# Scores of a tile moved into the next tile's slot, behind its k projections and an attention output, with the last transposes of q

**Trace summary.** One profiled execution on the slowest core, in us unless ns is written; L12 is line 12 of the kernel. 1 busy time (PEld: TensorE's weight loads), 2 busy tenths in 40 slices (PEclk: granted clock), 3 DMA queues, 4 the chain that ended last, 5 costly groups with the idle time before them and its releaser, 6 DMA issues.

```text
span 556.4 us, 11511 instructions; the slowest of 8 cores (551.5 to 556.4 us)
## 1 busy us (share of the span) xinstructions
PE 512.2 (92%) x4015; PEld 364.8 (66%) x4015; DVE 389.2 (70%) x880; ACT 316.5 (57%) x688; POOL 291.2 (52%) x438
## 2 busy tenths in 40 slices
PE   8699999999779999999999999999999999989886
PEld 5356765766557667667676676676766766767566
DVE  3344556658577788687787887887877878768734
ACT  2444655454444666657656666565575665655653
POOL 2421433225485574864846846657448566383510
PEclk9889999999898999999999999999999999899999
DMA  8940000020000200032001120030200300000000
GB/s 225 223 150 2 2 1 2 11 67 2 0 1 1 68 11 1 1 114 77 1 2 48 67 78 2 0 110 6 77 2 1 114 3 0 2 1 1 5 1 10
DMA packets 15291, 20.72 MB, mean 37 GB/s; under 512 B 1408, under 2 KB 11908, under 8 KB 14468
## 3 DMA queue, kind: packets, MB, share of 16 engines
q1 hardware_dynamic: 15236, 20.00, 12.0%
HBM read 19.82 MB, written 0.18 MB: 36 GB/s over the span
## 4 chain that ended last, share of the span: by engine, by line
PE 33%; POOL 27%; DVE 20%; issue 11%; ACT 3%; SPq 2%; DMA 1%; DVEq 0%; POOLq 0%
POOL T L416 10%; POOL T L409 10%; DVE NML L1120 4%; PE bank L566 4%; PE bank L673 4%; DVE RSL L1128 4%; DVE T L1097 4%; PE bank L651 3%; PE bank L758 3%; PE bank L718 3%; PE bank L575 3%; ACT PR L922 3%; PE bank L590 2%; DVE SS L1104 2%; DVE T L1096 2%
## 5 line engine op out<-in xcount | busy, mean ns | idle before, releaser
L409 POOL TENSOR_TENSOR T<-T 128x512 f32<-128x512 f32 x72 | 91.9, 1276 | 22.4 <-DVE T L1097 20.9
L440 POOL TENSOR_TENSOR PL<-PL,RIL 128x512 f32<-128x512 f32 x36 | 37.5, 1043 | 115.4 <-DVE RIL L1131 115.4
L416 POOL TENSOR_TENSOR T<-T,RN 128x512 f32<-128x512 f32 x72 | 74.9, 1052 | 6.5
L701 PEld LDWEIGHTS bank<-YS,WU 128*128 128x128 f32 x576 | 69.6, 192 | 7.7 <-issue 7.7
L701 PE MATMUL bank<-YS,WU 128*128 128x128 f32 (+1 forms) x576 | 72.2, 274 | 0.0
L651 PE MATMUL bank<-ident,T 128*128 128x128 f32 x288 | 45.7, 289 | 26.0 <-POOL T L416 18.7
L468 POOL TENSOR_SCALAR PR<-PR,RI 128x512 f32<-128x512 f32 x48 | 32.6, 692 | 66.5 <-DVE RI L1212 66.3
L631 PE MATMUL bank<-WQK,ZA 128*128 128x512 f32 x144 | 66.7, 605 | 0.0
L651 PEld LDWEIGHTS bank<-ident,T 128*128 128x128 f32 x288 | 31.3, 144 | 46.9 <-POOL T L416 25.2
L692 PE MATMUL bank<-PT,XK 64*128 64x512 f32 x132 | 59.6, 641 | 0.0
L922 ACT ACTIVATE PR<-PR,NM 128x512 f32<-128x512 f32 x48 | 34.3, 715 | 43.3 <-DVE NM L1237 43.3
(11 more groups left out here) (117 smaller groups left out, 962.9 us busy)
## 6 DMA issues: line engine op xcount, KB each, us to landing
WQK<-wqk_dram SPq DMA_DIRECT2D x6, 1024.0 KB, 6.7
WVT<-wvt_dram SPq DMA_DIRECT2D x6, 512.0 KB, 5.1
WO<-wo_dram SPq DMA_DIRECT2D x6, 512.0 KB, 6.5
W1S<-w_dram SPq DMA_DIRECT2D x6, 341.0 KB, 7.5
MASK<-mask_dram SPq DMA_DIRECT2D x3, 256.0 KB, 10.7
W2S<-w_dram SPq DMA_DIRECT2D x6, 114.0 KB
WR<-attn_Wr_dram SPq DMA_DIRECT2D x1, 512.0 KB, 11.8
W<-attn_Wk_dram SPq DMA_DIRECT2D x1, 384.0 KB, 5.9
```

What stands on the lines that cost most here:

```text
L409: pool.tensor_tensor(t1, t1, t2[:, :, ::-1, :], ALU.add).then_inc(s_rot.sem, 1)
L416: pool.tensor_tensor(t1, t1, r, ALU.mult).then_inc(s_scaled.sem, 1)
L701: m = pe.matmul(MISC[:, part(t, Y)], WU[l % 2][:, h, :], YS[:, h, part(t)], start=h == 0, stop=h == HEADS - 1)
```

**Starting point.**

| quantity | value |
|---|---|
| median of three runs | 559.73 us |
| the profiled execution | 558.66 us, span of its slowest core 556.4 us |
| busy in the span | TensorE 92%, VectorE 70%, ScalarE 57%, GpSimd 52% |
| chain that ended last | TensorE 33%, GpSimd 27%, VectorE 20%, issue 11% |
| rotary multiply, each of its two instructions (L1096, L1097) | 686 and 681 ns |
| softmax maximum and shift of half a tile (L1120, L1124) | 692 and 691 ns |
| softmax sum and reciprocal of half a tile (L1128, L1131) | 675 and 203 ns |
| sum of squares of one block (L1104) | 671 ns |
| one small GpSimd step of the inverse norms (L428 to L434) | 206 to 233 ns |
| from 240 to 480 us, TensorE busy: four transposes of one block (L651) / one `vo` part (L718) / `ffn_down` (L768) | 0.62 / 1.16 / 0.83 us |

**Reference program.**

```
def attn_layer(x, Wqkv, qs, ksc, Wo):            # x: (4, 512, 128), 16 heads of 64
    q, k, v = split heads of x @ Wqkv
    q = l2norm(q) * qs;  k = l2norm(k) * ksc
    q = q * cos * scale + rotate_half(q) * sin * scale
    k = k * cos / scale + rotate_half(k) * sin / scale
    out = softmax(8.0 * q k^T within the window and the one before it, masked) @ v
    return out @ Wo
def ffn_layer(x, ...):
    xn = layernorm(x);  a, gate = split(xn @ W1 + b1)
    return a * gelu(gate) @ W2 + b2
for i in range(6):
    x = attn_layer(shift_tokens(x), ...) + x
    x = ffn_layer(shift_tokens(x), ...) + x
```

**Modification.** TensorE's list: `front` 2 and 3 move behind the attention output, and q's last transposes and both scores of tile k-1 stand in slot k, the transposes ahead of the attention output and the scores behind it. `vo`'s second part becomes the last piece of a slot. VectorE, ScalarE and GpSimd take tile k's k half first and the softmax of tile k-1 behind it. The PSUM banks of probabilities, heads and q transposes are dealt out anew, with the waits that go with them.

```
-        P_TURN, HEAD, QK_TURN = TURN[0:2], (TURN[2], *TURN), (*TURN, TURN[0])
+        P_TURN, HEAD, QK_TURN = (TURN[2], TURN[0]), (TURN[1], TURN[2], TURN[0], SCORE[1]), (*TURN, TURN[0])
...
 GpSimd, for k in SLOTS:
-  normalise(k-1,0)  rotate(k,0)  normalise(k-1,1)  clamp(k,0)  rotate(k,1)  inverse_norms(k,0)  scale(k,0)  scale(k,1)
-  clamp(k,1)  rotate(k,2)  inverse_norms(k,1)  scale(k,2)  rotate(k,3)  scale(k,3)
+  rotate(k,0)  rotate(k,1)  clamp(k,0)  inverse_norms(k,0)  scale(k,0)  scale(k,1)  normalise(k-1,0)  normalise(k-1,1)
+  rotate(k,2)  clamp(k,1)  rotate(k,3)  inverse_norms(k,1)  scale(k,2)  scale(k,3)
...
 TensorE, for k in SLOTS (keep_clock and the cases of first and last slots left out):
-  front(k,0..3)  attn_out(k-2, to 1)  turn_probs(k-1,0)  attn_out(k-2, 2 to 9)  turn_probs(k-1,1)  attn_out(k-2, from 10)
-  turn_x(k)  heads(k-1, first)  ffn_centre(k-2)  heads(k-1, second)  ffn_var(k-2)  heads(k-1, rest)
-  turn_qk(k,0)  turn_qk(k,1)  vo(l, first part)  fold_bias  turn_qk(k,2)  ffn_up(k-2)  vo(l, second part)
-  turn_qk(k,3)  ffn_down(k-2)  scores(k,0)  scores(k,1)
+  front(k,0)  front(k,1)  turn_qk(k-1,3)  attn_out(k-2)  scores(k-1,0)  scores(k-1,1)
+  turn_x(k)  front(k,2)  ffn_centre(k-2)  front(k,3)  ffn_var(k-2)  turn_qk(k,0)  turn_qk(k,1)
+  turn_probs(k-1,0)  turn_probs(k-1,1)  vo(l, first part)  fold_bias  heads(k-1, all)
+  ffn_up(k-2)  turn_qk(k,2)  ffn_down(k-2)  vo(l, second part)
...
 ScalarE, for k in SLOTS:
-  exp(k-1,0)  square(k,0)  exp(k-1,1)  square(k,1..3)  keep_probs(k-1,0)  guess_norms(k,0)  keep_probs(k-1,1)  keep_x(k)
-  keep_heads(k-1, first)  ffn_square  guess_norms(k,1)  keep_heads(k-1, middle)  ffn_guess  keep_heads(k-1, last)
-  keep_k(k,0)  keep_k(k,1)  [table]  ffn_gelu(k-2)  keep_q(k,0)  keep_q(k,1)  [table]
+  square(k,0)  square(k,1)  keep_q(k-1,1)  guess_norms(k,0)  exp(k-1,0)  keep_x(k)  square(k,2)  exp(k-1,1)
+  ffn_square  square(k,3)  keep_k(k,0)  ffn_guess  keep_k(k,1)  keep_probs(k-1,0)  keep_probs(k-1,1)
+  keep_heads(k-1, to the last two)  guess_norms(k,1)  [table]  keep_heads(k-1, last but one)  ffn_gelu(k-2)
+  keep_heads(k-1, last)  keep_q(k,0)  [table]
...
 VectorE, for k in SLOTS:
-  shift(k-1,0)  shift(k-1,1)  sums(k-1,0)  products(k,0)  sums(k-1,1)  norms(k,0)  norms(k,1)  products(k,1)  norms(k,2)
-  residual(k-2)  norms(k,3)  products(k,2)  ffn_eps  products(k,3)  ffn_rstd  ffn_scale  keep_x(k)  keep_vo  fold_bias
-  keep_q(k,0)  gate(k-2)  keep_vo  keep_q(k,1)  ffn_residual(k-2)
+  products(k,0)  products(k,1)  keep_q(k-1,1)  norms(k,0)  norms(k,1)  residual(k-2)  shift(k-1,0)  shift(k-1,1)
+  sums(k-1,0)  sums(k-1,1)  keep_x(k)  products(k,2)  ffn_eps  norms(k,2)  norms(k,3)  ffn_rstd  ffn_scale
+  products(k,3)  keep_vo  fold_bias  gate(k-2)  keep_q(k,0)  ffn_residual(k-2)  keep_vo
...
 waits of TensorE:
 turn_qk:
-                    elif c < 3:
-                        pe.wait_ge(s_hkept.sem, s_hkept.at(g - 1, c + 1))
-                    if c == 3:
+                    elif c > 1:
+                        pe.wait_ge(s_hkept.sem, s_hkept.at(g - 1, c - 1))
+                    if g == 0 and c == 3:
                         pe.wait_ge(s_kkept.sem, s_kkept.at(g, 0))
 turn_probs:
+                    if a == 1 and here(g + 1):
+                        pe.wait_ge(s_kkept.sem, s_kkept.at(g + 1, 0))
 heads:
+                        if here(g + 1):
+                            pe.wait_ge(s_kkept.sem, s_kkept.at(g + 1))
-                    if i == 3 and 0 in turns(g):
-                        pe.wait_ge(s_hkept.sem, s_hkept.at(g, 0))
+                    if i == 3 and here(g + 1):
+                        pe.wait_ge(s_prod.sem, s_prod.at(g + 1, 3))
 vo:
+                        if q % 2:
+                            pe.wait_ge(s_hkept.sem, s_hkept.at(k - 1))
```

More of the change, by code:

```diff
@@ L486, in _ @@
                 for k in SLOTS:
-                    if here(k - 1):
-                        normalise(k - 1, 0)
                     if here(k):
                         rotate(k, 0)
-                    if here(k - 1):
-                        normalise(k - 1, 1)
-                    if here(k):
+                        rotate(k, 1)
                         clamp(k, 0)
-                        rotate(k, 1)
                         inverse_norms(k, 0)
@@ L498, in _ @@
                         scale(k, 1)
+                    if here(k - 1):
+                        normalise(k - 1, 0)
+                        normalise(k - 1, 1)
+                    if here(k):
+                        rotate(k, 2)
                         clamp(k, 1)
-                        rotate(k, 2)
+                        rotate(k, 3)
                         inverse_norms(k, 1)
                         scale(k, 2)
-                        rotate(k, 3)
                         scale(k, 3)
@@ L815, in _ @@
                         turn_qk(0, 2)
-                        turn_qk(0, 3)
-                        scores(0, 0)
-                        scores(0, 1)
                 for k in SLOTS:
                     if here(k):
[L823 to L828, removed]
-                    if here(k - 1):
-                        turn_probs(k - 1, 0)
-                    if here(k - 2) and k < TOTAL:
-                        attn_out(k - 2, first=2, last=9)
-                    if k == 1:
[L834 to L840, removed]
+                        front(k, 0)
+                        front(k, 1)
+                    if here(k - 1):
+                        turn_qk(k - 1, 3)
+                    if here(k - 2) and k <= TOTAL:
+                        attn_out(k - 2)
+                    if here(k - 1):
+                        scores(k - 1, 0)
+                        scores(k - 1, 1)
+                    if k == 1:
+                        keep_clock(10, MISC)
                     if here(k):
@@ L843, in _ @@
                         turn_x(k, 1)
-                    for i in turns(k - 1)[:1]:
-                        heads(k - 1, i)
+                        front(k, 2)
                     if here(k - 2):
                         ffn_centre(k - 2)
-                    for i in turns(k - 1)[1:2]:
-                        heads(k - 1, i)
+                    if here(k):
+                        front(k, 3)
                     if here(k - 2):
@@ L853, in _ @@
                         norm_var(TILES - 1)
-                    for i in turns(k - 1)[2:]:
-                        heads(k - 1, i)
                     if here(k):
@@ L858, in _ @@
                         turn_qk(k, 1)
+                    if here(k - 1):
+                        turn_probs(k - 1, 0)
+                        turn_probs(k - 1, 1)
                     l, parts = vo_parts(k)
-                    for q in parts if k == 1 else parts[:1]:
+                    for q in parts[:1]:
                         vo(l, q)
@@ L864, in _ @@
                         fold_bias(k // TILES)
-                    if here(k):
-                        turn_qk(k, 2)
+                    for i in turns(k - 1):
+                        heads(k - 1, i)
                     if k >= TOTAL:
@@ L873, in _ @@
                         attn_out(k - 1)
-                    for q in () if k == 1 else parts[1:]:
-                        vo(l, q)
                     if here(k):
-                        turn_qk(k, 3)
+                        turn_qk(k, 2)
                     if here(k - 2):
                         ffn_down(k - 2)
-                    if here(k):
-                        scores(k, 0)
-                        scores(k, 1)
+                    for q in parts[1:]:
+                        vo(l, q)
             @block.scalar
@@ L1011, in _ @@
                         keep_q(0, 0)
-                        keep_q(0, 1)
                 for k in SLOTS:
+                    if here(k):
+                        square(k, 0)
+                        square(k, 1)
+                    if here(k - 1):
+                        keep_q(k - 1, 1)
+                    if here(k):
+                        guess_norms(k, 0)
                     if here(k - 1):
@@ L1018, in _ @@
                     if here(k):
-                        square(k, 0)
+                        keep_x(k)
+                        square(k, 2)
                     if here(k - 1):
                         exp(k - 1, 1)
[L1022 to L1035, removed]
                     if here(k - 2):
@@ L1038, in _ @@
                     if here(k):
-                        guess_norms(k, 1)
-                    for i in turns(k - 1)[1:-1]:
-                        keep_heads(k - 1, i)
+                        square(k, 3)
+                        keep_k(k, 0)
                     if here(k - 2):
@@ L1045, in _ @@
                         norm_guess(TILES - 1)
+                    if here(k):
+                        keep_k(k, 1)
+                    if here(k - 1):
+                        keep_probs(k - 1, 0)
+                        keep_probs(k - 1, 1)
+                    for i in turns(k - 1)[:-2]:
```

(39 more changed lines are left out.)

**Effect.** Run time went up by 5.0%.

The changed kernel takes 587.6 us (median of four runs, 586.3 to 589.55) against 559.96 us for the kernel before: a ratio of 1.0501, 95% interval 1.0462 to 1.0539, so 5% slower. The profiled execution took 587.29 us, the span of its slowest core is 585.2 us.

What follows compares the result with a forecast made beforehand. A ring of in-order lists was taken as the bound: 23.9 us a slot against 22.4, so 1.5 us over 17 slots, 26 us, plus 2 to 4 us at the last tile less the start's saving: 587 us, range 574 to 602.

Steps and rivals of the forecast that it cites:

- The kernel before: TensorE busy 37.9 of 40 us, idle 1.1 us a slot: Reading of TensorE in the layers at full clock: idle 2.1 in 40 us, much of it transposes held back.
- The ring of 23.9 us a slot: One slot's forced order through TensorE, VectorE, GpSimd and TensorE again: 7.9, 10.3, 3.5 and 2.2 us, against 22.4 before.
- TensorE's first piece: On TensorE, k projections 1.9, q transposes 0.6, attention output 4.0, first half of the scores 1.4: 7.9 us.
- VectorE's piece: On VectorE, softmax, q's products, sums of squares and small layer norm steps up to q's second products: 10.3 us.
- GpSimd's four small steps: On GpSimd, between the last rotation (1.3 us) and a scaling (1.05 us): 1.2 us.
- The last tile waits for an attention output too, 2 to 4 us less what the start saves: At the kernel's end, the last tile's scores wait for an attention output: 2 to 4 us, less the start's saving.
- The way to the other side, 545 us: Ring below TensorE's own 21 us a slot; no wait for scaled q gives back 15 us; faster by over 2%: chance 0.04.

**Why the prediction was right, and which of its terms were not.**

The main cause: the scores of a tile were put behind the attention output (3.7 us of TensorE), so VectorE's softmax starts late (its first maximum 5.47 us after the first k product, 4.18 us with the scores ahead), q's last products stand behind it in VectorE's list, and the rotation, scaling and transposes that must come before the next tile's projections start late too. One turn of this ring, a slot, is 23.05 us where the kernel before needed 22.15. With the scores put ahead of the attention output again, and three operations of VectorE and ScalarE (a copy of q, the residual, an exponential) ordered to match, the slot took 22.2 us and the kernel 560.96 us, a ratio of 1.0017 to the kernel before. A second cause is that TensorE's longer idle let its granted clock fall more often: matmuls that nobody reads, put into two of its waits, took 10.0 us off.

- **The direction and the time.** Forecast 587 us, range 574 to 602; measured 587.6. The forecast was slower by a ring of in-order lists, and that is what happened. But that the time was hit to 1 us is luck: the ring was priced too high and the clock not at all, and the two errors cancel.
- **The kernel before: TensorE busy 37.9 of 40 us, idle 1.1 us a slot.** Right as a reading. It would have made a poor bound: the version with six added matmuls a slot had TensorE busier than the changed kernel and was 10 us faster.
- **The ring of 23.9 us a slot (TensorE from the k projections to the scores, VectorE to q's last products, GpSimd's rotation and scaling, TensorE's last pieces): the step that failed in size.** Its members and their order were right, found one by one in the timeline. It measures 23.17 us in the slot read there and 23.05 on average. TensorE's first piece was 7.3 us, not 7.9: a group there starts before the one ahead of it ends (q's transposes at 361.88, the projections' end at 362.04), so busy times of groups can't be added. VectorE's piece was 10.0, not 10.3. GpSimd's four small steps of 206 to 233 ns were priced at 1.2 us, more than the sum of their times, and rightly: from the first to the scaling it is 1.26 us (378.56 to 379.82). And the ring was held against 22.4 us, the stretch from the first maximum to the last divided by 17, which holds slots at half clock and runs 1.4 us too far, to the last tile's second maximum, instead of the 22.15 of undisturbed slots. So 1.5 us a slot was forecast and 0.9 is the ring's: 15 us, not 26.
- **The clock: the term that was missing.** The prediction took full clock as given. The changed kernel spends 38 to 55 us of its slots at half clock, the kernel before 7 to 19; filling TensorE's two waits with matmuls that nobody reads took 10.0 us off (577.62 us) with the slot at full clock unchanged at 23.07 us. Against the kernel before, which lost some time to half clock too, it is about 6.5 us between the first slot and the last. The Trainium skill, in "TensorE: Matmul & The Clock Gate", section "What's actually happening", says that the low clock is the default and activity releases it; the run with those matmuls in the waits agrees, by a mean granted clock of 0.98 instead of 0.94 and by those 10 us.
- **The last tile waits for an attention output too, 2 to 4 us less what the start saves.** This step missed. The end costs nothing (28.8 us behind the last maximum, 28.9 before, and the last slot is 1.0 us shorter), and the start saves nothing: the first maximum comes 3.3 us later and the first slot takes 28.2 us instead of 21.8. That slot was no shorter with the unread matmuls (28.3 us), and 24.8 us with the scores ahead; what the rest of it comes from, the six unread matmuls of `keep_clock` left out of it among other things, was not tested.
- **The way to the other side, 545 us, with the ring below TensorE's own work of 21 us.** Did not come. Even with the scores ahead of the attention output the slot was 22.2 us, and TensorE's wait for the scaled q, which the 545 us had going away, is there again at another set of transposes (0.99 us in the slot read of the changed kernel, 1.28 us in one with the scores ahead).

That the ring carries the time was tested apart from its members' order on TensorE. With q's last products ahead of the layer norm's small steps on VectorE, and the guess of the norms ahead of the heads' copies on ScalarE, nothing else changed, the kernel took 570.81 us and the slot 22.4; with VectorE's move alone 584.53 us and 22.85. With both moves and the unread matmuls it took 566.24 us. What stays open: how the 14 us (17 x 0.85) that the version with the scores ahead gained at full clock share out between its moves, and why the clock held there (7 to 17 us at half clock within the slots) while the kernel with both list moves, with nearly the same slot, had 17 to 31.

The Trainium skill, in "Perfetto Trace Analysis", section "Identifying the Most-Contended Engine", warns that TensorE's busy share is a poor measure of how near a kernel is to its limit. The runs agree: 92% busy in the kernel before, 89% both in the changed kernel and in the version that is as fast as the one before.

**What to carry to other kernels.**

When every engine works an in-order list in a software pipeline, price a reorder as a ring: walk from one projection to the next through the lists, taking each list's piece from a timeline (first start to last end) rather than adding up mean or busy times of groups, and hold it against slots of the kernel before at the same clock. Work that nobody waits for yet, here the attention output, belongs behind what another engine is waiting for; and when it is moved, the lists of all engines that touch it have to be moved with it, or the wait only changes place. Longer idle on TensorE can cost a second time through its clock, so read the granted clock stretch by stretch before and after.

**What the runs showed of the hardware.**

Putting a small instruction of VectorE beside a large one of GpSimd had a price that no list shows. VectorE's 128x128 product of two SBUF tiles in the layer norm (L128) in the changed kernel, and then in the kernel with q's last products and the guess of the norms moved ahead (duration min/median/max, first and last start):

```profile
L128 DVE TENSOR_TENSOR VEF<-RSF,VEF x21: 257/291/293, 90.0 to 577.9; 128x128 f32<-128x128 f32 x15, 128x96 f32<-128x96 f32 x6
```

```profile
L128 DVE TENSOR_TENSOR VEF<-RSF,VEF x21: 291/1264/1267, 89.9 to 560.2; 128x128 f32<-128x128 f32 x15, 128x96 f32<-128x96 f32 x6
```

It takes 1.26 us instead of 0.29 in most of its calls: it starts 0.15 us after GpSimd's rotation (343.44 against 343.29), and ends 0.15 us behind it (344.71 against 344.56). In the changed kernel, where the rotation starts 2 us after it, it took 0.29 us. The Trainium skill, in "SBUF — State Buffer", section "SBUF: two separate sides", says that VectorE and GpSimd share a pair of SBUF ports that one of them holds for a whole instruction; the rows agree with that, though no run here took the rotation away to prove it.

The second: the granted clock did not follow the length of a slot alone. Six unread matmuls a slot, 0.94 and 0.83 us in two waits, brought the mean clock from 0.94 to 0.98; the kernel with q's last products and the guess of the norms moved ahead and the one with the scores ahead have nearly the same slot (22.4 and 22.2 us) and ran at 0.96 and 0.98. In the changed kernel a slot with 7 us at half clock was 1.5 to 2.0 us longer than its like with none.
